# A Mamba-2 scan step: exponential and gram mask of the decays in one piece, or per PSUM bank

## What was changed

The exponential and the product with `gram` are each made in two instructions of 512 columns, one per PSUM bank. The semaphores `decay_filled`, `decay_ready` and `mask_ready` now count two per step: the product into bank 0 raises `decay_filled` by itself, the exponential of a bank waits for that bank, and the product with `gram` for that bank's exponential. The head products wait for both halves.

```diff
@@ GpSimd, spread_decay @@
-                need(pool, decay_filled, n)
+                need(pool, decay_filled, 2 * n)
@@ ScalarE, scan @@
-                    act_e.wait_ge(decay_filled, n + 1)
-                    nc.scalar.activation(decay_psum, decay_psum, ACT.Exp).then_inc(decay_ready, 1)
+                    for half in range(2):
+                        act_e.wait_ge(decay_filled, 2 * n + half + 1)
+                        nc.scalar.activation(bank(half), bank(half), ACT.Exp).then_inc(decay_ready, 1)
@@ VectorE, scan @@
-                    dve.wait_ge(decay_ready, n + 1)
                     need(dve, intra_filled, n)
-                    nc.vector.tensor_tensor(
-                        decay.rearrange("p h (u t) -> p u h t", u=2), decay_psum,
-                        gram[:, tile, :].rearrange("p (u t) -> p u t", u=2).unsqueeze(2)
-                        .broadcast_to([P, 2, SSM_HEADS, HALF]), ALU.mult) \
-                        .then_inc(mask_ready, 1)
+                    for half in range(2):
+                        tokens = slice(half * HALF, (half + 1) * HALF)
+                        dve.wait_ge(decay_ready, 2 * n + half + 1)
+                        nc.vector.tensor_tensor(
+                            decay[:, :, tokens], decay_psum[:, half],
+                            gram[:, tile, tokens].unsqueeze(1).broadcast_to([P, SSM_HEADS, HALF]), ALU.mult) \
+                            .then_inc(mask_ready, 1)
@@ TensorE, scan @@
                     pe.wait_ge(a_upper_ready, n + 1)
-                    need(pe, mask_ready, n)
+                    need(pe, mask_ready, 2 * n)
                     whole = a_step[:, 0, :].unsqueeze(2).broadcast_to([P, SSM_HEADS, HALF])
-                    product(bank(0), [(later_half[:, 0, :], a_upper[:, 0])])
+                    product(bank(0), [(later_half[:, 0, :], a_upper[:, 0])]).then_inc(decay_filled, 1)
                     product(bank(1), [(later_half[:, 0, :], whole), (later_half[:, 1, :], a_upper[:, 1])]) \
                         .then_inc(decay_filled, 1)
...
-                    pe.wait_ge(mask_ready, n + 1)
+                    pe.wait_ge(mask_ready, 2 * n + 2)
                     pe.wait_ge(xdt_ready, n + 1)
```

## What the kernel has to compute

```python
def step(h, inputs):
    dA_t, dt_t, B_t, x_t, C_t = inputs
    dBx = jnp.einsum('bh,bn,bhp->bhpn', dt_t, B_t, x_t)
    h = h * dA_t[:, :, None, None] + dBx
    y = jnp.einsum('bhpn,bn->bhp', h, C_t)
    return (h, y)
...
_, ys = jax.lax.scan(step, h0, (tm(dA), tm(dt), tm(Bm), tm(x), tm(Cm)))
y = jnp.moveaxis(ys, 0, 1) + D[None, None, :, None] * x
y = rmsnorm(y * jax.nn.silu(z), ssm_norm_w)
return jnp.einsum('ble,de->bld', y, out_proj_w)
```

## Where the time went without the edit

| | |
|---|---|
| median of 3 runs | 559.96 us (557.9 to 562.16) |
| profiled execution: its own time, span | 560.84 us, 559.1 us |
| TensorE busy over the whole span | 513.2 us, 92% |
| VectorE, ScalarE, GpSimd busy | 370.0, 299.0, 214.4 us |
| stretch 111 to 211 us (the scan): PE, DVE, ACT, POOL busy | 94.46, 80.24, 70.82, 71.36 us |
| granted TensorE clock in that stretch | 1.00 of full |
| mean of L966 (exponential), L1292 (mask), 16 of each | 1.01 us, 1.23 us |

### Its profile

How to read it: one execution, slowest core, us unless ns; L and a number is a source line. 1 busy time by engine, 2 the same in 40 slices (tenths; PEclk the granted TensorE clock), 3 DMA queues, 4 the chain that set the end, 5 groups by cost and what they waited for, 6 DMA issues and landing times.

```text
span 559.1 us, 9363 instructions
## 1 busy us (share of the span) xinstructions
PE 513.2 (92%) x3160; PEld 440.4 (79%) x3160; DVE 370.0 (66%) x748; ACT 299.0 (53%) x650; POOL 214.4 (38%) x233
## 2 busy tenths in 40 slices
PE   6989999699999996999999996999999989999994
PEld 5878788477777675788889885999899778898983
DVE  4739765578877888666764779788778354646333
ACT  4877458776777776553341666657555251414130
POOL 1442023777767765435241543000800033424250
PEclk9889999999999997899999998999799999999997
DMA  8100420200000005100000000000000000101011
GB/s 307 55 2 2 47 51 2 104 2 0 0 0 0 0 0 206 58 1 0 2 1 0 2 1 1 1 1 0 2 2 1 1 1 1 39 1 38 1 38 39
DMA packets 12319, 14.12 MB, mean 25 GB/s; under 512 B 5498, under 2 KB 10362, under 8 KB 12026
## 3 DMA queue, kind: packets, MB, share of 16 engines
q1 hardware_dynamic: 12282, 13.64, 7.8%
HBM read 10.74 MB, written 2.26 MB: 23 GB/s over the span
## 4 chain that ended last, share of the span: by engine, by line
PE 72%; DVE 13%; ACT 7%; issue 3%; POOL 2%; DMA 1%; DVEq 0%; SPq 0%; POOLq 0%; ACTq 0%
PE psum L1570 51%; PE psum L1910 6%; PE psum L1782 6%; DVE work L1292 3%; PE psum L1897 3%; ACT psum L966 3%; DVE q_pairs L1452 2%; DVE work L1209 2%; DMA wide<-in_win 1%; PE psum L1611 1%; DVE stream L1382 1%; PE psum L1796 1%; POOL act_low L745 1%; DVE late L1475 1%; PE psum L1598 1%
## 5 line engine op out<-in xcount | busy, mean ns | idle before, releaser
L745 POOL TENSOR_TENSOR act_low<-late,act_high 128x512 fp32r<-128x512 f32 x44 | 56.9, 1293 | 71.4 <-ACT act_high L1020 71.4
L1012 ACT ACTIVATE late<-psum 128x512 f32<-128x512 f32 (+1 forms) x48 | 28.6, 596 | 81.5 <-PE psum L1570 81.5
L1396 DVE TENSOR_TENSOR late<-late,psum 128x512 f32<-128x512 f32 x44 | 30.0, 685 | 43.3 <-PE psum L1570 40.2
L1209 DVE SCALAR_TENSOR_TENSOR work<-psum,vec,work 128x509 f32<-128x509 f32 (+2 forms) x72 | 48.2, 738 | 0.0
L1020 ACT CAST act_high<-late 128x512 fp32r<-128x512 f32 (+1 forms) x48 | 29.5, 614 | 31.2 <-PE psum L1570 23.8
L1782 PEld LDWEIGHTS psum<-work 128*128 128x128 f32 x256 | 29.8, 191 | 18.9 <-DVE work L1292 17.0
L1910 PEld LDWEIGHTS psum<-values,probT 128*128 128x128 f32 (+1 forms) x320 | 37.7, 195 | 3.5 <-ACT probT L1091 3.3
L1910 PE MATMUL psum<-values,probT 128*128 128x51 f32 (+2 forms) x320 | 39.5, 281 | 0.5 <-ACT probT L1091 0.5
L1367 DVE TENSOR_TENSOR late<-psum,stream 128x256 f32<-128x256 f32 x32 | 13.4, 422 | 39.6 <-PE psum L1570 32.9
L1098 ACT ACTIVATE prob<-prob 128x616 f32<-128x616 f32 x32 | 23.0, 718 | 31.0 <-DVE prob L1479 31.0
L558 POOL TENSOR_SCALAR block_in_rstd<-cross_mean_var 128x4 f32<-128x4 f32 x4 | 0.8, 193 | 99.5 <-DVE cross_mean_var L1513 99.4
(11 more groups left out here) (230 smaller groups left out, 1584.4 us busy)
## 6 DMA issues: line engine op xcount, KB each, us to landing
stream<-in_x SPq DMA_DIRECT2D x4, 512.0 KB, 9.7
out<-late SPq DMA_DIRECT2D x4, 512.0 KB, 2.9
ffn_gu<-in_ffn_gu SPq DMA_DIRECT2D x1, 1536.0 KB, 8.4
mlp_gu<-in_mlp_gu SPq DMA_DIRECT2D x1, 1408.0 KB, 6.2
wide<-in_win SPq DMA_DIRECT2D x1, 768.0 KB, 7.5
mlp_down<-in_mlp_down SPq DMA_DIRECT2D x1, 768.0 KB, 4.2
ffn_down<-in_ffn_down SPq DMA_DIRECT2D x1, 768.0 KB, 10.7
keys<-keys SPq DMA_DIRECT2D x4, 154.0 KB
```

The lines of the kernel that those rows point to most:

```text
L745: nc.gpsimd.tensor_tensor(act_low[:, m, :], act[:, m % 2, :], act_high[:, m, :].bitcast(f32), ALU.subtract).then_inc(p.act_ready, 1)
L1012: nc.scalar.activation(silu_gate[0:rows, m % 2, :], bank(2 + 2 * (m % 2))[0:rows], ACT.Silu) \
L1209: nc.vector.scalar_tensor_tensor(conv[:, m + u, shift:], psum[:, at + 512 * u:at + 512 * u + BLOCK - shift], conv_w[:, conv_place[m + u], ...
L1396: nc.vector.tensor_tensor(act[:, m % 2, :], silu_gate[:, m % 2, :], bank(3 + 2 * (m % 2)), ALU.mult) \
```

## A guess before measuring

The scan's loop through TensorE, ScalarE and VectorE was taken as the bound, then TensorE alone. Saving 0.4 us a step over 15 steps, 6 us, gave 554.0 us, between 551.2 and 558.2.

## Measured

The kernel now needs 1.6% less time.

The changed kernel takes 549.73 us (median of 4, 548.74 to 554.12), before 559.79 us. The ratio is 0.9841, 95% interval 0.981 to 0.9873; by the ratio it is 8.9 us faster, 7.1 to 10.6 (the two medians differ by 10.1 us).

The account below looks back on a forecast made before the run.

Parts of the forecast that it names:

- the loop ran through the exponential and the mask: Scan step: closed loop through TensorE, ScalarE's exponential and VectorE's gram product back to the head products, about 6.6 us a step.
- When the masked decays are done: Scan step: the second half of the product with gram ends near 156.0 to 156.1, 0.4 to 0.5 us earlier.
- TensorE then sets the step: Scan: head products begin at 156.1 in place of 156.53, then TensorE bounds the loop; 0.4 us over 15 steps.
- the two engines might hold each other up (the way to be slower): Scan: second exponential held up while VectorE reads adjoining bank; 0.2 us a step gives 563 us; slower by over 1%: 0.03.
- the stages behind the scan only move ahead: Stages after the scan: they only move ahead with it; no separate size given.

## Afterwards

### Why the prediction was right in its mechanism and wrong in its size

The main cause of the 8.9 us is that the exponential on ScalarE and the product with the gram tile on VectorE (the mask), which stood one behind the other on the loop of each scan step, now overlap and start sooner, so that they no longer hold up TensorE. A step of the scan fell from 6.62 to 6.015 us, and 14 steps at 0.61 us are 8.5 us. The runs with parts of the change divide the 0.61 us:

| exponential | mask | first exponential waits for | mean step, us | against before |
|---|---|---|---|---|
| whole | whole | both banks | 6.62 | |
| whole | halves | both banks | 6.68 | +0.06 |
| halves | whole | its own bank | 6.39 | -0.23 |
| halves | halves | both banks | 6.26 | -0.36 |
| halves | halves | its own bank | 6.015 | -0.61 |

Overlap alone is worth 0.36 us, and the early start on bank 0 another 0.25 us; taken the other way about, early-starting exponentials alone 0.23 and then the halved masks 0.38. Each by itself, the two make 0.59 of the 0.61 us. Halving the mask with no exponential to overlap is worth nothing.

Point by point:

- **That the loop ran through the exponential and the mask, with TensorE waiting for them: right.** Before each set of head products the profile had TensorE idle for 0.33 to 0.35 us, counted from a modelled end; by the spacing of starts it stood for 0.51 us. VectorE was idle for 1.09 us before the mask. Both idle times are gone in the changed kernel.
- **When the masked decays are done: nearly right, too late by some 0.2 us.** The prediction put them 0.4 to 0.5 us earlier; they came 0.63 us earlier (2.66 us after the first decay product, against 3.29). The start of the first exponential was as forecast (0.63 us behind the first decay product; forecast 0.66), but the pair took 1.07 us, not 1.16 and issue time, and the two masks 1.29 us from start to end with no gap for the register work of the second wait, where about 1.4 to 1.5 was allowed.
- **That TensorE then sets the step: right, but its time was mis-sized, and this is the step that failed.** The prediction took 0.43 us off a step, rounded to 0.4, over 15 steps: 6 us. It let the head products begin 0.94 us after the start of the state product (the last product ahead of them), close to that product's modelled end; they begin 0.86 us after it. That is 0.08 us a step. And it gave nothing for the head products themselves. As long as TensorE waited for the masks, the 16 matmuls took 2.00 us, and on the mean 3.29 us lay between the first of them and the next decay product. Now the masks end about 0.2 us before TensorE is free (0.17 in the step shown), the first weights are loaded beneath the product ahead, and it is 1.89 and 3.18 us: 0.11 us a step. Together 0.43 + 0.08 + 0.11 is 0.62, against 0.61 measured, and 14 steps at 0.61 are 8.5 us. Where a run made TensorE wait again, the 3.29 us came back: with both halves of the exponential held until both banks were full, and with a shorter state product.
- **How the wait and the weight load hang together.** The Trainium skill, "TensorE: Matmul & The Clock Gate", section "Step-by-step: what each phase is for", says that the next weights are pulled ahead and loaded while the current matmul runs. By that rule, the trace agrees: the load of the head weights starts at 157.91, under the state product, and the first head matmul at 158.03, while in the kernels that waited load and matmul start at the same time.
- **That the two engines might hold each other up (the way to be slower): it did not happen.** The first mask reads bank 0 while the second exponential works on bank 1, and the pair of exponentials took 1.07 us in the changed kernel as in the one whose mask was whole and came later. The Trainium skill, "PSUM — Partial Sum Buffer", section "Specifications (TRN2)", states that both can use PSUM in parallel at full bandwidth without a bank collision; the trace agrees, with 1.07 us in both kernels.
- **That the stages behind the scan only move ahead: right.** 9.4 of the 11.0 us between the two profiles are there at the end of the scan. The other 1.6 lie in stages that weren't changed: attention took 2.8 us less (87.00 us at a granted clock of 1.00 against 89.80 at 0.96), and the stages between the scan and attention 1.2 us more.

Why it stops at 6 us a step: the paths through the three engines now end within about 0.2 us of each other. TensorE has no idle time to be seen between its matmuls in a step. VectorE starts the first mask at 156.57, 0.05 us after its gating product ends (155.83 + 0.69), and the first exponential, at 0.58 us for 512 columns, would be done by about 156.41 (an estimate from 155.83). The masks end 0.17 us before the head products begin. With 0.42 us of TensorE's work taken out of a step (the state product of four heads left out) the step was 5.97 us, only 0.05 shorter. Which of VectorE's and ScalarE's instructions would have to go next was not tried.

### What to carry to other kernels

Where three engines hand one tile round a loop, cut it at a boundary that the producer passes anyhow (here the PSUM bank), and cut both consumers: the exponential alone brought -0.23 us a step, the mask alone +0.06, both -0.61. Price the second instruction from the trace (0.06 us each here, 1.07 against 1.01 and 1.29 against 1.23), and the gain by the engine that becomes the bound. For that engine take the spacing of starts in back-to-back work, not modelled ends, and count that its first weight load goes beneath the work ahead once it no longer waits.

### What the runs showed of the hardware

- A set of 16 fp32 matmuls of 64 columns, each with its own weights, took 2.00 us when TensorE came out of a wait for those weights, and 1.89 us when it didn't; up to the first decay product behind the set it was 3.26 to 3.31 against 3.15 to 3.20 us. Five kernels that waited late in the scan and one that did not show it.
- A chain of waits that names TensorE alone doesn't show that it never waited: with a wait of 0.15 us in each step, the modelled end of a pipelined product (1.02 us long, where the next could start after 0.86) covered it. The start of the first weight load showed it: together with its matmul where TensorE had waited (both at 153.25), 0.12 us ahead of it where it had not (157.91 and 158.03). The idle time in front of the weight loads was no proof, as it stood in both, 0.81 and 0.55 us.
- A second wait on a register value inside VectorE's loop cost nothing to be seen while its semaphore had already been raised: the two masks took 1.29 us from start to end, with and without exponentials running beside them.
